# Moving the smoothing products of a quantised feed-forward head from GpSimd to VectorE

## The chip, the cores and the metric
The kernel runs on the 8 cores of one Trainium2 chip. Each core takes one sequence of 256 tokens as two tiles of 128 rows (tile 0 and tile 1); the weights are the same on all cores, and no core talks to another. The metric is the device time of the slowest core in microseconds.

## The reference, cut to what matters
`x` holds 8 sequences of 256 token numbers. A table sum (four contexts), then a four-layer tower (128 wide, a decaying scan and an MLP in each layer) with an output product to 1024 columns, then the head that the change touches:

```python
h = tok(x)                                   # (8, 256, 1024)
h = h + attn(layernorm(h))                   # the tower
h = h + ffn(layernorm(h))                    # the head

def dynamic_quant(x, inv_smooth):            # scale from the largest magnitude of a row
    xs = x.astype(float32) * inv_smooth
    scale = maximum(max(abs(xs), axis=-1, keepdims=True) / 127, 1e-8)
    return clip(round(xs / scale), -127, 127), scale

xb = x.astype(bfloat16)                      # 128 rows x 1024 in a tile
qg, sg = dynamic_quant(xb, inv_gate)
qu, su = dynamic_quant(xb, inv_up)
gate = (qg @ w_gate.T) * sg * s_wgate        # 512 columns
up = (qu @ w_up.T) * su * s_wup
inter = clip(silu(gate) * up, -10, 10).astype(bfloat16)
qi, si = dynamic_quant(inter, inv_inter)
out = (qi @ w_down.T) * si * s_wdown         # 1024 columns
```

## The kernel before
Every engine has its instruction order written out by hand; semaphores tie the engines together. Nothing is planned at run time: an instruction that waits holds all that stands behind it on its engine.

*Up to the head.* The embedding and the tower fill the first 82 us or so. Tile 1 runs one phase behind tile 0. In five of the slots of the tower's loop ScalarE also makes the magnitudes of the smoothing rows (`smoothings`, L445 to L452, 128x512 each): of `inv_g` and `inv_u` into the space of `x_t` (there called `inv_abs`), and of `inv_i`.

*The head, engine by engine.* Index t is the tile, m is 0 for gate and 1 for up, h a half of 512 columns.
- PE: `output_product` (L735) writes the tower's result to PSUM. Later `turn_q(t, m)` transposes the rounded values in 8 blocks (L742), `product(t, m, h)` multiplies with `wg` or `wu` (L753, 8 matmuls of 512 columns for one t and m), `turn_inter` (L761) and `down` (L770) do the last product. PE's order: turn (0,0), product (0,0), turn (0,1), first half of product (0,1), turn (1,0), second half of product (0,1), product (1,0), turn (1,1), product (1,1), turn_inter(0), down(0), turn_inter(1), down(1).
- VectorE (the profile's DVE): statistics of the norm (L1127, L951); `absolute` clears the sign of the bf16 rows `xb` with a mask (L1133) into `xb_abs`; `largest(t, m)` (L1143) multiplies `xb_abs` by the magnitudes of the smoothing row and takes the row's largest value in one instruction, which reads out its result in a short second one; `scale` (L1148) and `inverse` (L1153) make `qs` and `qr`; `quantise` (L1160) scales and rounds the products `xs` for (0,1) and (1,0). Then come `gate_scaled` (L1165), `up_factor` (L1171), `inter_product` (L1177), `inter_clip` (L1181), `inter_abs` (L1133 again), `inter_largest` (L1190), `inter_scale`, `inter_inverse`, `inter_quantise` (L1205, tile 1 alone), and `output` (L1210, L1214).
- GpSimd (POOL): `rstd` (L285, a power) and `head_shift` (L343) for the norm; `smoothed(t, m, h)` (L349) makes the signed products `xs` that are to be rounded, 8 halves in all; `smoothed_inter` (L354) the same for `ixs`; `add_out` (L359) adds the residual to the first half of each tile's output. `POOL_HALVES = (1, 1)` says how many halves of each tile GpSimd adds; VectorE adds the others at L1214.
- ScalarE (ACT): `head_norm` (L462) writes `xb`, `copy_h1` (L468) the residual, `quantise` (L475) rounds (0,0) and (1,1), `copy_turned` (L481) brings the transposes back to SBUF as bf16, `gate_silu` (L486), `quantise_inter(0)` (L498), `copy_inter` (L492). Its order in the middle is: `copy_turned(0, 1)`, `gate_silu(0)`, `copy_turned(1, 0)`, `quantise(1, 1)`, `copy_turned(1, 1)`, `gate_silu(1)`.
- SyncE (SP) sends each half of the output off when its add is done (L239), in the order of tile and half.

So a product by a smoothing row is made twice: signed on GpSimd, to be rounded, and in magnitude on VectorE, to find the largest. Rounding waits for both (`qr_done` and `xs_done`).

Of the kernel before, what the change touches and what calls it, by code (L numbers as in the profile page):

```python
# [32 lines left out]
def tower_kernel(nc, d, out):  # L33
# [29 lines left out]
    with ctx:  # L63
# [66 lines left out]
        xb_abs = sb("xb_abs", [P, TILES, V], BF16)  # L130

        inv_abs = [x_t[:, m, :] for m in range(2)]
# [7 lines left out]
        ib, ib_abs, qi_t = (sb(n, [P, TILES, I], BF16) for n in ("ib", "ib_abs", "qi_t"))  # L140
        inv_i_abs = sb("inv_i_abs", [P, I])
# [30 lines left out]
        def half(x, h):  # L172
            return x[:, h * HALF:(h + 1) * HALF]
# [5 lines left out]
        sums_copied lnw_turned lnw_copied inv_abs_done carry_ready carry_step table_step""".split()  # L179
# [3 lines left out]
        norm3_done turned_last hn_copied h1_done h1_copied shift_done xb_done xb_abs_done xs_done scale_step qr_done  # L183
        rounded turned copied gate_done up_done gs_done sl_done uf_done inter_step ixs_done
# [18 lines left out]
        POOL_HALVES = (1, 1)  # L203
# [17 lines left out]
        def _(sp):  # L221
# [14 lines left out]
            for t in TILE:  # L236
                for h in range(2):
                    sp.wait_ge(s("oo_done", t), h + 1) if h < POOL_HALVES[t] else sp.wait_ge(s("o2_done", t), 1)
                    sp.dma_start(out[t * P:(t + 1) * P, h * HALF:(h + 1) * HALF], half(oo[t][:, :], h))\  # L239
                        .then_inc(s("stored", t), 16)  # L240
# [5 lines left out]
        def _(pool):  # L246
# [99 lines left out]
            def smoothed(t, m, h):  # L346

                pool.wait_ge(s("xb_done", t), h + 1)
                g.tensor_tensor(half(xs[m][t][:, :], h), half(xb[:, t, :], h), half((inv_u if m else inv_g)[:, :], h),  # L349
                                ALU.mult).then_inc(s("xs_done", t), 1)  # L350

            def smoothed_inter(t):
                pool.wait_ge(s("inter_step", t), 2)
                g.tensor_tensor(ixs[:, t, :], ib[:, t, :], inv_i[:, :], ALU.mult).then_inc(s("ixs_done", t), 1)  # L354

# [27 lines left out]
        def _(act):  # L383
# [49 lines left out]
            for k, (bank, _, at, n) in enumerate(weight_groups):  # L433
# [11 lines left out]
            smoothings = [(half(inv_abs[m], h), half(src[:, :], h)) for m, src in enumerate((inv_g, inv_u))  # L445
                          for h in range(2)] + [(inv_i_abs[:, :], inv_i[:, :])]
# [369 lines left out]
        def _(dve):  # L816
# [508 lines left out]
```

## Time and profile before

| what | value |
|---|---|
| time before, median of 3 runs | 125.61 us (124.79 to 127.65) |
| the profiled execution, its own time | 125.49 us |
| its span (slowest core, core 5) | 123.7 us |
| spans of the 8 cores | 121.4, 122.7, 123.4, 122.1, 121.9, 123.7, 121.5, 122.7 us |
| mean granted TensorE clock of the cores | 0.883 to 0.924 of full |

The time is 1.8 us longer than the span, which runs from the first to the last instruction. All starts below are us from the span's start. The granted clock has two levels here, 1.00 (2.4 GHz) and 0.50 (1.2 GHz); a value between is a stretch that holds both.

### The profile page before, as it was taken

Reading aid. Unit: us, or ns where it says so; the run is one execution under the profiler, and the core shown is the slowest. Engines: PE = TensorE matmul, PEld = TensorE weight load, DVE = VectorE, ACT = ScalarE, POOL = GpSimd, SP = SyncE. Lnnn points to the kernel's source line nnn. Section 1 sums busy time; section 2 is a strip of 40 time slices with the busy share of each in tenths; the row PEclk is TensorE's granted clock in tenths of the full one; section 3 lists DMA queues with packets and bytes.
Section 4 is the critical chain, followed back from the end, with each engine's and each line's share of the span. In section 5 each row is a group of like instructions: output and inputs, shape, how many; then the busy total and the mean of one; then the engine's idle time right before and its main releaser. Section 6 shows DMA issues by size and latency. Waiting matters only on the chain.

```text
span 123.7 us, 1544 instructions; the slowest of 8 cores (121.4 to 123.7 us)
## 1 busy us (share of the span) xinstructions
PE 90.3 (73%) x494; PEld 64.3 (52%) x494; DVE 85.5 (69%) x297; ACT 37.5 (30%) x81; POOL 53.6 (43%) x72
## 2 busy tenths in 40 slices
PE   0498537996639977989999999998328816978340
PEld 0492036983239865868878878866022404342110
DVE  2839299029997567767667695634894999468991
ACT  0039403000003211441514414123549506273200
POOL 7797502045754416533132331304979930304250
PEclk9999965579995999999999999999975695599997
DMA  2399999999999700499999800000000000000044
GB/s 30 73 269 237 301 295 336 166 372 252 300 257 121 201 1 0 66 170 143 162 156 167 167 0 5 0 0 0 0 0 0 0 0 0 0 0 8 0 170 170
DMA packets 5769, 14.20 MB, mean 115 GB/s; under 512 B 1536, under 2 KB 1792, under 8 KB 5376
## 3 DMA queue, kind: packets, MB, share of 16 engines
q0 software_dynamic: 1584, 7.34, 27.4%
q1 hardware_dynamic: 3456, 6.69, 20.5%
q10 hardware_dynamic: 720, 0.06, 0.5%
q8 instruction: 4, 0.07, 0.2%
q14 instruction: 5, 0.04, 0.1%
HBM read 16.16 MB, written 1.05 MB: 139 GB/s over the span
## 4 chain that ended last, share of the span: by engine, by line
PE 41%; DVE 32%; DMA 12%; POOL 5%; issue 4%; ACT 2%; DVEq 0%; POOLq 0%
DMA win<-in_win 7%; PE psum L625 6%; PE psum L753 5%; PE psum L638 5%; DMA part<-in_tok_table,tok_rows 5%; PE psum L584 5%; PE psum L565 5%; PE psum L602 4%; DVE part L1143 3%; PE psum L545 3%; DVE xb_abs L1133 3%; DVE part L1210 2%; DVE part L1214 2%; DVE part L1160 2%; DVE n L956 2%
## 5 line engine op out<-in xcount | busy, mean ns | idle before, releaser
L285 POOL TENSOR_TENSOR rs<-mv,half_exp 128x1 f32<-128x1 f32 x22 | 13.1, 603 | 32.3 <-DVE mv L951 32.2
L638 PE MATMUL psum<-w,hid 128*128 128x128 f32 x64 | 9.9, 285 | 0.0
L625 PE MATMUL psum<-z,w 128*128 128x128 f32 x64 | 9.3, 288 | 0.5 <-ACT z L398 0.4
L584 PE MATMUL psum<-rdiag,n 128*128 128x128 f32 x36 | 7.8, 317 | 2.3 <-DVE rdiag L962 2.0
L742 PE MATMUL psum<-ident_half,part 128*128 128x128 f16 x32 | 3.7, 287 | 7.9 <-ACT part L475 4.3
L251 POOL DMA_INDIRECT part<-in_tok_table,tok_rows x8 | 7.9, 988 | 2.4 <-issue 2.4
L638 PEld LDWEIGHTS psum<-w,hid 128*128 128x128 f32 x64 | 8.2, 191 | 1.3 <-ACT hid L403 1.3
L625 PEld LDWEIGHTS psum<-z,w 128*128 128x128 f32 x64 | 7.7, 191 | 1.9 <-ACT z L398 1.8
L294 POOL TENSOR_TENSOR sy<-y,rot 128x128 f32<-128x128 f32 x8 | 4.3, 534 | 9.7 <-ACT y L394 8.3
L742 PEld LDWEIGHTS psum<-ident_half,part 128*128 128x128 f16 x32 | 3.0, 130 | 10.1 <-issue 5.3
L538 PE MATMUL psum<-part,ident 128*128 128x512 f32 x16 | 7.9, 614 | 0.4 <-DMA part<-in_tok_table,tok_rows 0.4
L398 ACT COPY z<-psum 128x128 f32<-128x128 f32 x8 | 2.1, 266 | 19.7 <-PE psum L584 19.7
L354 POOL TENSOR_TENSOR ixs<-ib,inv_i 128x512 f32<-128x512 bf16 x2 | 2.5, 1266 | 11.8 <-DVE ib L1181 11.8
L403 ACT ACTIVATE hid<-psum 128x256 f32<-128x256 f32 x16 | 6.2, 384 | 4.6 <-PE psum L625 4.1
L584 PEld LDWEIGHTS psum<-rdiag,n 128*128 128x128 f32 x36 | 5.4, 188 | 4.2 <-DVE rdiag L962 3.5
L674 PE MATMUL psum<-ident,cols 128*128 128x128 f32 x16 | 3.8, 429 | 4.9 <-DMA lnl<-in_lnl 4.9
L753 PE MATMUL psum<-wg,q_t 128*128 128x512 bf16 x16 | 6.9, 606 | 0.4 <-ACT q_t L481 0.4
L988 DVE TENSOR_TENSOR cy<-y,rot 128x128 f32<-128x128 f32 x8 | 2.9, 360 | 6.0 <-ACT y L394 6.0
L556 PE MATMUL psum<-ident,h 128*128 128x128 f32 x16 | 3.9, 423 | 4.3 <-DVE h L935 4.3
L481 ACT ACTIVATE q_t<-psum,small 128x512 bf16<-128x512 f16 x8 | 5.1, 684 | 5.9 <-PE psum L742 5.9
L946 DVE BATCH_NORM_STATS2 st_row<-psum 128x6 f32<-128x128 f32 x16 | 4.8, 297 | 3.0 <-PE psum L602 2.0
L1143 DVE CUSTOM_DVE_ANT_0 part<-xb_abs,x_t 128x1024 f32<-128x1024 bf16 x4 | 6.5, 1628 | 0.1
(170 smaller groups left out, 229.3 us busy)
## 6 DMA issues: line engine op xcount, KB each, us to landing
w<-in_w SPq DMA_DIRECT2D x8, 256.0 KB, 8.5
wg<-in_wg POOLq DMA_DIRECT2D x1, 1024.0 KB, 10.5
wu<-in_wu POOLq DMA_DIRECT2D x1, 1024.0 KB, 16.5
wd<-in_wd POOLq DMA_DIRECT2D x1, 1024.0 KB, 21.6
out<-part SPq DMA_DIRECT2D x4, 256.0 KB, 2.1
win<-in_win SPq DMA_DIRECT2D x1, 512.0 KB, 8.8
wout<-in_wout SPq DMA_DIRECT2D x1, 512.0 KB, 10.6
inv_g<-in_inv_gate SPq DMA_DIRECT2D x1, 512.0 KB, 10.4
```

The source lines that it names most:

```text
L251: g.indirect_dma_start(part[t][k][:, :], None, d["tok_table"].rearrange("k r v -> (k r) v"), bass.IndirectOffsetOnAxis(ap=tok_rows[:, t * ...
L285: g.tensor_tensor(rs[:, t, :], mv[:, t, 1:2], half_exp[:, 0:1], ALU.pow).then_inc(s("ln_rstd", t), 1)
L403: a.activation(hid[:, t, h * 2 * P:(h + 1) * 2 * P], psum[:, BANK_W1 + h, 0:2 * P], ACT.Silu).then_inc(s("hid_done", t), 1)
L481: a.activation(half(q_t[m][t][:, :], h), halves((PAIR_U if m else PAIR_G) + h), ACT.Identity, bias=minus_offset).then_inc(s("copied", t), 1)
L538: last = t_.matmul(psum[:, PAIR_FIRST[t] + h, :], ident[:, :], half(part[t][k][:, :], h), start=start, stop=stop, skip_group_check=True)
L565: last = t_.matmul(residual(t), x_t[:, t, k * P:(k + 1) * P], win[:, k, :], start=(k == 0), stop=(k == KV - 1))
L584: return t_.matmul(psum[:, bank, 0:P], src[:, t, :], rdiag[:, t, :], start=False, stop=True, skip_group_check=True)
L625: last = t_.matmul(psum[:, BANK_W1 + k // 2, k % 2 * P:(k % 2 + 1) * P], w1[:, l, k * P:(k + 1) * P], z[:, t, :], start=False, stop=True, ...
L638: last = t_.matmul(residual(t), hid[:, t, k * P:(k + 1) * P], w2[:, l, k, :], start=False, stop=(l == LAYERS - 1 and k == KF - 1), skip_gr ...
L742: last = t_.transpose(halves((PAIR_U if m else PAIR_G) + k // 4)[:, (k % 4) * P:(k % 4 + 1) * P], rounded_halves(xs[m][t][:, :], k), ident ...
L753: last = t_.matmul(psum[:, (BANK_UP if m else BANK_GATE)[t], :], q_t[m][t][:, k * P:(k + 1) * P], (wu if m else wg)[:, k, :], start=(k == ...
L1143: v.tensor_tensor_reduce(od[t][:, :], xb_abs[:, t, :], inv_abs[m], 1.0, 0.0, ALU.mult, ALU.max, amax[:, t, m:m + 1]).then_inc(s("scale_ste ...
```

## The change
VectorE makes the signed smoothing products by itself (`smoothed` and `inter_smoothed`, tensor_tensor) and takes the largest magnitude from those products with one `tensor_reduce` that applies the absolute value. GpSimd makes no products; the sign masks, the magnitudes of the smoothing rows on ScalarE and their tiles are gone. Order on VectorE: `gate_scaled(0)` goes from behind `scale(1, 0)` to behind `largest(1, 1)`, `gate_scaled(1)` from ahead of `inter_largest(0)` to behind it. `POOL_HALVES` becomes `(2, 0)`: GpSimd adds both halves of tile 0's output, VectorE both of tile 1's, each right behind its L1210.

```diff
-        POOL_HALVES = (1, 1)
+        POOL_HALVES = (2, 0)
@@ SyncE
-                    sp.wait_ge(s("oo_done", t), h + 1) if h < POOL_HALVES[t] else sp.wait_ge(s("o2_done", t), 1)
+                    sp.wait_ge(s("oo_done", t), h + 1) if h < POOL_HALVES[t] \
+                        else sp.wait_ge(s("o2_done", t), h - POOL_HALVES[t] + 1)
@@ GpSimd
             head_shift(0)
-            pool.wait_ge(s("loaded_ffn"), 16 * len(ffn_loads))
-            smoothed(0, 0, 0)
-            smoothed(0, 0, 1)
-            smoothed(0, 1, 0)
             head_shift(1)
-            smoothed(0, 1, 1)
-            for m in range(2):
-                for h in range(2):
-                    smoothed(1, m, h)
-            smoothed_inter(0)
-            smoothed_inter(1)
             add_out(0)
             add_out(1)
@@ ScalarE
-                if n == FIRST_STEADY:
-                    act.wait_ge(s("loaded_ffn"), 16 * len(ffn_loads))
-                if n < FIRST_STEADY + len(smoothings):
-                    a.activation(*smoothings[n - FIRST_STEADY], ACT.Abs).then_inc(s("inv_abs_done"), 1)
@@ quantise on ScalarE and on VectorE
-                act.wait_ge(s("xs_done", t), 2 * m + 2)
-                dve.wait_ge(s("xs_done", t), 2 * m + 2)
@@ VectorE
-            def absolute(t):
-                for h in range(2):
-                    dve.wait_ge(s("xb_done", t), h + 1)
-                    clear_sign(half(xb_abs[:, t, :], h), half(xb[:, t, :], h)).then_inc(s("xb_abs_done", t), 1)
+            def smoothed(t, m):
+                if m:
+                    tt(xs[1][t][:, :], xb[:, t, :], inv_u[:, :], ALU.mult).then_inc(s("xs_done", t), 1)
+                else:
+                    for h in range(2):
+                        dve.wait_ge(s("xb_done", t), h + 1)
+                        tt(half(xs[0][t][:, :], h), half(xb[:, t, :], h), half(inv_g[:, :], h), ALU.mult)\
+                            .then_inc(s("xs_done", t), 1)
 
             def largest(t, m):
-                dve.wait_ge(s("xb_abs_done", t), 2)
-                v.tensor_tensor_reduce(od[t][:, :], xb_abs[:, t, :], inv_abs[m], 1.0, 0.0, ALU.mult, ALU.max,
-                                       amax[:, t, m:m + 1]).then_inc(s("scale_step", t), 1)
+                dve.wait_ge(s("xs_done", t), m + 2)
+                v.tensor_reduce(amax[:, t, m:m + 1], xs[m][t][:, :], mybir.AxisListType.X, ALU.max,
+                                apply_absolute_value=True).then_inc(s("scale_step", t), 1)
@@
-            def inter_abs(t):
+            def inter_smoothed(t):
                 dve.wait_ge(s("inter_step", t), 2)
-                clear_sign(ib_abs[:, t, :], ib[:, t, :]).then_inc(s("inter_step", t), 1)
+                tt(ixs[:, t, :], ib[:, t, :], inv_i[:, :], ALU.mult).then_inc(s("inter_step", t), 1)
             def inter_largest(t):
-                v.tensor_tensor_reduce(half(od[t][:, :], 0), ib_abs[:, t, :], inv_i_abs[:, :], 1.0, 0.0, ALU.mult,
-                                       ALU.max, imax[:, t, :]).then_inc(s("inter_step", t), 1)
+                v.tensor_reduce(imax[:, t, :], ixs[:, t, :], mybir.AxisListType.X, ALU.max,
+                                apply_absolute_value=True).then_inc(s("inter_step", t), 1)
@@ VectorE, output
-                if POOL_HALVES[t] < 2:
-                    dve.wait_ge(s("od_done", t), 2)
-                    tt(half(oo[t][:, :], 1), half(od[t][:, :], 1), half(h0[:, t, :], 1), ALU.add)\
-                        .then_inc(s("o2_done", t), 1)
+                    if h >= POOL_HALVES[t]:
+                        dve.wait_ge(s("od_done", t), h + 1)
+                        tt(half(oo[t][:, :], h), half(od[t][:, :], h), half(h0[:, t, :], h), ALU.add)\
+                            .then_inc(s("o2_done", t), 1)
@@ VectorE, the order
-            dve.wait_ge(s("inv_abs_done"), 5)
-            absolute(0)
+            dve.wait_ge(s("loaded_ffn"), 16 * len(ffn_loads))
+            smoothed(0, 0)
             largest(0, 0)
             scale(0, 0)
             inverse(0, 0)
             head_stats(1, 0)
             head_stats(1, 1)
             aggregate(1, LN_HEAD, 2)
+            smoothed(0, 1)
             largest(0, 1)
             scale(0, 1)
             inverse(0, 1)
             quantise(0, 1)
-            absolute(1)
+            smoothed(1, 0)
             largest(1, 0)
             scale(1, 0)
-            gate_scaled(0)
             inverse(1, 0)
             quantise(1, 0)
+            smoothed(1, 1)
             largest(1, 1)
+            gate_scaled(0)
             scale(1, 1)
             inverse(1, 1)
             up_factor(0)
             inter_product(0)
             inter_clip(0)
-            inter_abs(0)
+            inter_smoothed(0)
+            inter_largest(0)
             gate_scaled(1)
-            inter_largest(0)
```

## Rows read from the trace of the kernel before

**Rows 1.** The page: the chain that ended last, by engine.
```profile
PE 41%; DVE 32%; DMA 12%; POOL 5%; issue 4%; ACT 2%; DVEq 0%; POOLq 0%
```
**Rows 2.** The same chain in order of time (start, us, what), the head.
```profile
96.69 2.35 DVE xb_abs L1133 x2
```
**Rows 3.** VectorE's timeline, core 5 (start, us, engine, line, operation).
```profile
86.65 0.29 DVE L1133 TENSOR_SCALAR xb_abs<-xb 128x512 uint16<-128x512 uint16 x1 [1.77 <-ACT xb L462]
88.14 2.06 DVE L1143 CUSTOM_DVE_ANT_0 part<-xb_abs,x_t 128x1024 f32<-128x1024 bf16 x1
...
90.44 0.16 DVE L1153 RECIPROCAL qr<-qs 128x1 f32<-128x1 f32 x1
...
91.97 1.16 DVE L1143 CUSTOM_DVE_ANT_0 part<-xb_abs,x_t 128x1024 f32<-128x1024 bf16 x1
...
93.17 0.15 DVE L1148 TENSOR_SCALAR qs<-amax 128x1 f32<-128x1 f32 x1
...
95.11 1.57 DVE L1160 TENSOR_SCALAR part<-part,qr,small 128x1024 f32<-128x1024 f32 x1 [1.59 <-POOL part L349]
...
101.25 0.74 DVE L1165 SCALAR_TENSOR_TENSOR gs<-psum,qs,s_g 128x512 f32<-128x512 f32 x1
...
102.09 0.81 DVE L1160 TENSOR_SCALAR part<-part,qr,small 128x1024 f32<-128x1024 f32 x1
...
111.88 0.69 DVE L1177 TENSOR_TENSOR it<-psum,uf 128x512 f32<-128x512 f32 x1 [0.26 <-PE psum L753]
...
113.39 1.53 DVE L1190 CUSTOM_DVE_ANT_0 part<-ib_abs,inv_i_abs 128x512 f32<-128x512 bf16 x1
...
119.81 1.20 DVE L1214 TENSOR_TENSOR part<-part,h 128x512 f32<-128x512 f32 x1
```
**Rows 4.** GpSimd's timeline, core 5.
```profile
92.13 1.40 POOL L285 TENSOR_TENSOR rs<-mv,half_exp 128x1 f32<-128x1 f32 x1 [0.91 <-DVE mv L951]
...
97.67 2.38 POOL L349 TENSOR_TENSOR part<-xb,inv_u 128x512 f32<-128x512 bf16 x2
...
119.20 1.26 POOL L359 TENSOR_TENSOR part<-part,h 128x512 f32<-128x512 f32 x1 [1.29 <-DVE part L1210]
```
**Rows 5.** PE's timeline, core 5.
```profile
93.48 3.57 PE L753 MATMUL psum<-wg,q_t 128*128 128x512 bf16 x8 [0.44 <-ACT q_t L481]
96.84 1.06 PE L742 MATMUL psum<-ident_half,part 128*128 128x128 f16 x8
98.34 1.02 PE L753 MATMUL psum<-wu,q_t 128*128 128x512 bf16 x4 [0.44 <-ACT q_t L481]
102.96 1.04 PE L742 MATMUL psum<-ident_half,part 128*128 128x128 f16 x8 [3.60 <-DVE part L1160]
...
105.50 3.29 PE L753 MATMUL psum<-wg,q_t 128*128 128x512 bf16 x8
...
109.88 1.89 PE L753 MATMUL psum<-wu,q_t 128*128 128x512 bf16 x8 [0.65 <-ACT q_t L481]
```
**Rows 6.** ScalarE's timeline, core 5.
```profile
58.93 0.27 ACT L398 COPY z<-psum 128x128 f32<-128x128 f32 x1 [2.73 <-PE psum L584]
...
102.02 0.63 ACT L486 ACTIVATE sl<-gs 128x512 f32<-128x512 f32 x1 [3.25 <-DVE gs L1165]
103.61 1.27 ACT L481 ACTIVATE q_t<-psum,small 128x512 bf16<-128x512 f16 x2 [0.96 <-PE psum L742]
```
**Rows 7.** VectorE's operations by form: count, busy us, mean ns.
```profile
L928 DVE TENSOR_TENSOR part<-part,part 128x1024 f32<-128x1024 f32 x1 | 1.2, 1226 | 2.4 <-DMA part<-in_tok_table,tok_rows 2.4
```
**Rows 8.** Stretches of core 5: PEclk is the granted clock.
```profile
101.00:102.00 1.00, 0.00 (x0) 0.00 (x0) 0.97 (x5) 0.00 (x0) 0.00 (x0) 0.75 0.00 0
...
108.00:109.00 1.00, 1.00 (x10) 0.62 (x9) 0.17 (x1) 0.00 (x0) 0.31 (x1) 0.84 0.00 0
```
**Rows 9.** The same of core 2.
```profile
102.00:103.00 1.00, 0.00 (x0) 0.00 (x0) 0.96 (x3) 0.53 (x1) 0.00 (x0) 1.00 0.00 0
```
**Rows 10.** Timeline of core 2: its last add on VectorE.
```profile
120.21 0.69 DVE L1214 TENSOR_TENSOR part<-part,h 128x512 f32<-128x512 f32 x1
```

More of the change, by code:

```diff
@@ L129, in tower_kernel @@
         xb = sb("xb", [P, TILES, V], BF16)
-        xb_abs = sb("xb_abs", [P, TILES, V], BF16)
-        inv_abs = [x_t[:, m, :] for m in range(2)]
         xs = [[part[t][m] for t in TILE] for m in range(2)]
@@ L139, in tower_kernel @@
         gs, sl, uf, it, ixs = (sb(n, [P, TILES, I]) for n in ("gs", "sl", "uf", "it", "ixs"))
-        ib, ib_abs, qi_t = (sb(n, [P, TILES, I], BF16) for n in ("ib", "ib_abs", "qi_t"))
-        inv_i_abs = sb("inv_i_abs", [P, I])
+        ib, qi_t = (sb(n, [P, TILES, I], BF16) for n in ("ib", "qi_t"))
         BANK_TURN1, BANK_TURN3 = 2, 3
@@ L178, in tower_kernel @@
         size_ready radius_ready powers_ready first_table tables_done diag_ready spread_split bias_moved win_summed
-        sums_copied lnw_turned lnw_copied inv_abs_done carry_ready carry_step table_step""".split()
+        sums_copied lnw_turned lnw_copied carry_ready carry_step table_step""".split()
         each = """first_done last_summed summed centred h0_turned x_copied projected hres_ready
@@ L182, in tower_kernel @@
         vr_done vi_done conv_added turn3_done z_done w1_done hid_done w2_done
-        norm3_done turned_last hn_copied h1_done h1_copied shift_done xb_done xb_abs_done xs_done scale_step qr_done
-        rounded turned copied gate_done up_done gs_done sl_done uf_done inter_step ixs_done
+        norm3_done turned_last hn_copied h1_done h1_copied shift_done xb_done xs_done scale_step qr_done
+        rounded turned copied gate_done up_done gs_done sl_done uf_done inter_step
         i_rounded turned_i copied_i down_done od_done oo_done o2_done
@@ L344, in head_shift @@
                     .then_inc(s("shift_done", t), 1)
[L346 to L354, printed above, removed]
             def add_out(t):
@@ L444, in _ @@
             conv_silu(1, 0)
-            smoothings = [(half(inv_abs[m], h), half(src[:, :], h)) for m, src in enumerate((inv_g, inv_u))
-                          for h in range(2)] + [(inv_i_abs[:, :], inv_i[:, :])]
             for n in range(FIRST_STEADY, LAST_SLOT):
                 slot(*phases(n), n == FIRST_STEADY)
-                if n == FIRST_STEADY:
-                    act.wait_ge(s("loaded_ffn"), 16 * len(ffn_loads))
-                if n < FIRST_STEADY + len(smoothings):
-                    a.activation(*smoothings[n - FIRST_STEADY], ACT.Abs).then_inc(s("inv_abs_done"), 1)
             def last_input(t):
@@ L496, in quantise_inter @@
                 act.wait_ge(s("inter_step", t), 6)
-                act.wait_ge(s("ixs_done", t), 1)
                 a.activation(ixs[:, t, :], ixs[:, t, :], ACT.Identity, bias=round_up, scale=qir[:, t, :])\
@@ L1203, in inter_quantise @@
                 dve.wait_ge(s("inter_step", t), 6)
-                dve.wait_ge(s("ixs_done", t), 1)
                 ts(ixs[:, t, :], ixs[:, t, :], qir[:, t, :], round_up, ALU.mult, ALU.add).then_inc(s("i_rounded", t), 1)
@@ L1261, in _ @@
             inter_clip(1)
-            inter_abs(1)
+            inter_smoothed(1)
             inter_largest(1)
```

2 lines of the change are left out of this document (removed).

## The prediction
> **What bounds the kernel now.** I read the page, the chain that ended last, and then each engine's timeline from 82 us on. The page's chain gives PE 41% and DVE 32% [rows 1]; the change touches only the head, so the chain in order of time matters more. It passes there through a GpSimd product, VectorE's rounding behind it, two sign masks, and then PE's products. The reader is to see durations that cannot be the instructions' own [rows 2]: the same instruction of `largest` takes 2.06 us at 88.14 and 1.16 us at 91.97 [rows 3]. The long one lies wholly beside GpSimd's products, the short one beside none. The masks' 2.35 us for a pair compare with 0.29 us for one half alone [rows 2, 3], and GpSimd multiplied from 94.98 to 100.05 (the last pair is in [rows 4]). Rounding takes 1.57 us beside a product, 0.81 us without [rows 3]. So VectorE loses about 0.9 us in each of two passes (the second is (1,0)'s), 0.8 us in rounding (0,1) and 1.8 us in the masks to its neighbour, and rounding (0,1) also waits 1.59 us for GpSimd's product (the row at 95.11, [rows 3]).
>
> VectorE's losses reach the end in this way. PE finishes the first half of product (0,1) at 99.36 and stands idle 3.60 us for VectorE's rounding of (1,0) [rows 5]. The granted clock falls in that gap: 0.75 over the microsecond from 101 is a fall at 101.5 [rows 8]. PE then works from 102.96, at the lower level until 108.3 (0.84 over the microsecond from 108 [rows 8]), without a pause: turn, half product, product (1,0) at 105.50, turn, product (1,1) at 109.88 [rows 5]. `inter_product(1)` at 111.88 waits for it, and VectorE's own row runs from there to the last add, which ends at 121.01 [rows 3].
>
> **The change, part by part.**
> *ScalarE's magnitudes.* Five instructions go from the tower's slots. ScalarE stood idle 2.73 us before its next copy all the same [rows 6], and nobody waits for them: nothing. They would cost their length only if that idle time were gone. The load that they waited for is now awaited by VectorE; it landed before the first of them, at about 50 us.
>
> *VectorE's row to `gate_scaled(0)`.* A product of 1024 columns from SBUF costs 1.23 us, one of 512 columns 0.69 us [rows 7, 10]. The reduction has no row here. Its nearest is today's `largest` without a neighbour, 1.20 us from its start to that of the scale (91.97 to 93.17, [rows 3]). I take 1.20. The ends are 0.60 (two elements at a time, as rounding's 0.81 us for 1024 columns suggests some instructions do) and 2.27 (half that speed). Scale and inverse take 0.38 us with their hops (0.15 and 0.16 busy), rounding 0.81 us [rows 3]. GpSimd now runs two little instructions per tile.
> - From 86.65, when `xb` comes: products (0,0) in halves 1.38, reduction 1.20, scale: the inverse starts at 89.42 instead of 90.44, 1.0 us sooner. The statistics of tile 1 stand between it and the next large instruction, 1.53 us (90.44 to 91.97, [rows 3]): 90.95.
> - (0,1): 1.23 + 1.20 + 0.38 + rounding 0.81 = 3.62 us: 94.57. Its products lie beside tile 1's power; that took 1.40 us beside `largest` (GpSimd had its result 0.4 us behind `largest`'s end, [rows 3, 4]) and does so again behind the product. So tile 1's `xb` comes 1.0 us sooner than before, well ahead of 94.57. Rounding (0,1) is ready before PE is through with product (0,0).
> - (1,0): 1.38 + 1.20 + 0.38 + 0.81 = 3.77 us: 98.34. This rounding ended at 102.90 before [rows 3], so PE's gap of 3.60 us goes, and the second half of product (0,1) ends near 99.9 at full clock. That is no gain yet, for the next link is late.
> - (1,1): products 1.23 + reduction 1.20: `gate_scaled(0)` starts at 100.77. It was at 101.25, because it stood ahead of these passes [rows 3]. Instructions back to back overlap by 0.07 us (rounding begins at 102.09, its successor at 102.82), four times, 0.3 us in all: 100.5.
>
> VectorE's own work grows, and the saved contention pays for it; 0.8 us of gain are left at this point.
>
> *ScalarE and PE behind it.* ScalarE holds `copy_turned(1, 0)` behind `gate_silu(0)`, and this behind `gate_scaled(0)`. That is 0.74 + 0.63 us and half a copy of 0.68 + 0.14 us to PE's start [rows 3, 6]: product (1,0) starts at 102.7. Before, PE's own queue had it at 105.50: 2.8 us sooner. But PE is idle from 99.9 to 102.7, 2.8 us, and before the clock fell 2.1 us into the idle time from 99.36 [rows 5, 8]. I take it that it falls again. Product (1,0) then lasts 3.36 us (93.48 to 96.84) instead of 3.13 (105.50 to 108.63) [rows 5]; the turn (1,1) is at the lower clock, so its first half comes 0.25 us later (1.06 against 0.61 us for eight). Product (1,1) starts at 107.6, and with the rise 5.4 us behind PE's restart, as before, at 108.1, it loses 0.25 us. `inter_product(1)` comes at 109.9, 2.0 us sooner.
>
> *The last chain.* Mask and `inter_largest` cost 0.32 us and 1.58 us to the scale, with the GpSimd product beside them [rows 3]; a product of 0.69 + 0.02 and a reduction of 0.72 come to 1.43: 0.47 us saved. Its reduction is bounded by 0.4 and 1.3 us, by the ends above.
>
> *The last adds.* VectorE drops one add of tile 0 and gets one more of tile 1. GpSimd's second add for tile 0 runs to 3.3 us behind the end of `inter_quantise(1)` (two results of 0.7 us, then 1.27 more from 2.0). VectorE has the first result of tile 1 at 2.7 us (down's first half at 2.0 us behind it, plus 0.7 us) and adds it. An add of 0.69 us alone [rows 10] takes 1.20 us here, for GpSimd's add at 119.20 ends at 120.46 and VectorE's 0.55 us later [rows 3, 4]. So: 3.3 + 0.55, then 0.7 for the second result and 0.69 for its add make 5.2 us. Before, it is 121.01 − 115.91 = 5.1 us. I book a loss of 0.1 us; the bounds are −0.6 and +0.5.
> The Trainium skill ("SBUF — State Buffer", Who interferes with whom) states that a VectorE instruction with two SBUF inputs contends with a GpSimd instruction that reads SBUF, and that `tensor_reduce` never does on this chip. By that rule the wait stays in the sum; without any contention the sum would end 0.5 us sooner, at 122.6. [Rows 3, 4] agree for the add; no row here has the reduction.
>
> *Sum.* 2.0 + 0.47 − 0.1 = 2.4 us off the profiled execution: 125.49 − 2.4 = 123.1 us (span 121.3 us and 1.8 us around it). The profiled execution is 0.1 us under the median, so both bases serve. This is −1.9%.
> Of the reduction the Trainium skill ("VectorE: DVE Perf Modes", Rules for kernel authors) says to expect the plain rate, as "it's the slowest DVE op", and to consider restructuring; with the N + 151 cycles at 0.96 GHz that the same page gives for an f32 add (its section on the TRN2 errata), an estimate of 1.22 us, the sum would be about 0.1 us later, 123.2. What speaks for the change is that today's fused instruction at 1.16 us has the same rate.
>
> **The rivals.**
> 1. *The clock stays up through PE's short gap.* For it: the gap is 2.8 us and not 3.60, and the fall came only 2.1 us into the last. On core 2, whose PE stood idle in the same place, it was still at 1.00 when core 5's had long fallen [rows 9]. Product (1,0) then takes about 1.8 us, the turn 0.6 us, product (1,1) starts at 105.8, `inter_product(1)` at 107.8: 4.1 us sooner instead of 2.0. Time 121.0. Against it: the time is the slowest of 8 cores, and one core with a low clock among the late ones suffices.
> 2. *The clock stays low through product (1,1) as well*, as PE starts again with less work behind it. 8 matmuls at the lower level take 3.4 instead of 1.7 us, 0.25 of which is booked: 1.4 us more, 124.5. Against it: the clock rose 5.4 us into the work before.
> 3. *The reduction is slow, and the change loses.* Place: the four reductions ahead of `gate_scaled(0)`, behind which ScalarE's copy (1,0) and with it product (1,0) stand; the last one of tile 1, half as wide, stands in the last chain. Each microsecond more in a reduction so costs 4.5 us. The gain of 2.4 us is gone from 2.4 / 4.5 = 0.53 us more, a reduction of 1.7 us, and from there on the kernel is slower than before. At half speed (2.27 us) it is 4.5 × 1.07 = 4.8 us more: 127.9. For it: no row has a `tensor_reduce`, and its way of taking a magnitude may cost a second pass. Against it: statistics and the fused instruction go at about one element a cycle.
>
> **How the numbers follow.** Forecast 0.60 (its own range 122.2 to 124.0), rival 1 0.21, rival 2 0.11, rival 3 0.08. The range reaches from rival 1 and the fast end of the reduction (0.60 us less in each, 4.5 × 0.60 = 2.7 us, 120.4), taken together as 120.6, to a little over rival 2, 124.9. A measurement can tell about 2% (2.5 us, so 123.1) from no change. The forecast lies on that line, so half of it counts as faster: 0.30 + 0.21 = 0.51. Rival 3 lies on the other line (128.1): half of it is slower, 0.04, half the same. Same: 0.30 + 0.11 + 0.04 = 0.45. Slower: 0.04.
>
> **What would show it.** In the changed profile: halves of the smoothing at 0.7 us and whole ones at 1.2; reductions near 1.2 us; `gate_scaled(0)` near 100.5 and product (1,0) near 102.7 in core 5's time (14 and 16 us behind the first smoothing); an idle gap on PE ahead of product (1,0) with the clock falling in it; VectorE without gaps from the first smoothing to `gate_scaled(0)`; an add of tile 1 stretched to over 1 us beside GpSimd's. The prediction is wrong if the reductions differ from 1.2 us by more than 0.3, if the clock in that gap stays at 1.00 on the slowest core, or if the chain behind `gate_scaled(0)` isn't ScalarE's copy.

## The result and the profile after
The changed kernel takes 122.13 us (median of 4 runs, 121.2 to 122.74) against 125.78 us for the kernel before (4 runs): a ratio of 0.9696, 95% interval 0.9642 to 0.975, 3.65 us less. The forecast was 123.1 us. The same kernel measured again later had 122.84 against 125.84 us, 0.979 (0.9726 to 0.9854): faster both times, but the second interval reaches past 0.98, so a gain of 2% is sure in the first measurement alone. The profiled execution has 121.2 us and a span of 119.4 us on core 5, again 1.8 us apart. Of these 4.3 us less span, 1.2 us arose before the head: `xb` came at 84.60 us instead of 85.77 us, for a reason that point 1 below treats.

The page of the changed kernel: busy times, and the chain by engine.
```profile
PE 86.8 (73%) x494; PEld 62.0 (52%) x494; DVE 83.7 (70%) x293; ACT 34.8 (29%) x76; POOL 40.4 (34%) x62
...
PE 42%; DVE 35%; DMA 7%; POOL 6%; issue 5%; ACT 3%; DVEq 0%; POOLq 0%
```
VectorE's timeline, core 5, answers to [rows 3].
```profile
85.48 1.29 DVE L1107 TENSOR_TENSOR part<-xb,inv_g 128x512 f32<-128x512 bf16 x2 [1.77 <-ACT xb L433]
86.81 1.22 DVE L1113 TENSOR_REDUCE amax<-part 128x1 f32<-128x1024 f32 x1
...
89.78 1.16 DVE L1103 TENSOR_TENSOR part<-xb,inv_u 128x1024 f32<-128x1024 bf16 x1
...
96.31 0.81 DVE L1129 TENSOR_SCALAR part<-part,qr,small 128x1024 f32<-128x1024 f32 x1
97.04 1.22 DVE L1103 TENSOR_TENSOR part<-xb,inv_u 128x1024 f32<-128x1024 bf16 x1
98.29 1.22 DVE L1113 TENSOR_REDUCE amax<-part 128x1 f32<-128x1024 f32 x1
99.42 0.74 DVE L1134 SCALAR_TENSOR_TENSOR gs<-psum,qs,s_g 128x512 f32<-128x512 f32 x1
...
108.14 0.69 DVE L1146 TENSOR_TENSOR it<-psum,uf 128x512 f32<-128x512 f32 x1 [0.26 <-PE psum L722]
...
114.60 0.90 DVE L1182 TENSOR_TENSOR part<-part,h 128x512 f32<-128x512 f32 x1
115.42 0.74 DVE L1178 SCALAR_TENSOR_TENSOR part<-psum,qis,s_d 128x512 f32<-128x512 f32 x1
116.19 0.69 DVE L1182 TENSOR_TENSOR part<-part,h 128x512 f32<-128x512 f32 x1
```
The reader is to see that no instruction up to `gs` is stretched any more: reductions take 1.22 us each, products of 1024 columns 1.16 and 1.22 us, rounding 0.81 us. Only the row at 114.60 is stretched, by GpSimd's two adds below.

GpSimd's timeline, core 5, answers to [rows 4].
```profile
89.95 1.40 POOL L282 TENSOR_TENSOR rs<-mv,half_exp 128x1 f32<-128x1 f32 x1 [5.38 <-DVE mv L920]
...
112.45 2.49 POOL L346 TENSOR_TENSOR part<-part,h 128x512 f32<-128x512 f32 x2 [20.74 <-DVE part L1178]
```
PE's and ScalarE's timelines, core 5, answer to [rows 5, 6].
```profile
97.64 1.03 PE L722 MATMUL psum<-wu,q_t 128*128 128x512 bf16 x4
101.55 3.31 PE L722 MATMUL psum<-wg,q_t 128*128 128x512 bf16 x8 [2.89 <-ACT q_t L451]
104.65 0.91 PE L711 MATMUL psum<-ident_half,part 128*128 128x128 f16 x8
106.15 1.89 PE L722 MATMUL psum<-wu,q_t 128*128 128x512 bf16 x8 [0.59 <-ACT q_t L451]
```
```profile
100.20 0.63 ACT L456 ACTIVATE sl<-gs 128x512 f32<-128x512 f32 x1 [4.29 <-DVE gs L1134]
100.73 1.25 ACT L451 ACTIVATE q_t<-psum,small 128x512 bf16<-128x512 f16 x2
```
Stretches of the changed kernel, core 5 (the last three columns: granted clock, DMA share, GB/s), answer to [rows 8].
```profile
100.00:101.00 1.00, 0.00 (x0) 0.00 (x0) 0.53 (x4) 0.80 (x2) 0.00 (x0) 1.00 0.00 0
101.00:102.00 1.00, 0.45 (x2) 0.22 (x3) 0.97 (x2) 1.00 (x3) 0.00 (x0) 0.93 0.00 0
...
105.00:106.00 1.00, 0.56 (x7) 0.38 (x5) 0.87 (x3) 0.68 (x2) 0.00 (x0) 0.86 0.00 0
```
The chain behind `gs` is as the page says: `gs`, `sl`, the copy, product (1,0) with 2.89 us of idle PE ahead of it, and a clock that falls at 101.9, just behind PE's restart, and is back at 105.3 (0.86 over the microsecond from 105).

**A common zero.** The cores come to the head at times 2 to 4 us apart, so all that follows is counted from the first product on VectorE in the changed kernel, 0.88 us behind the start of ScalarE's first `xb` (85.48 against 84.60; before, 86.65 against 85.77, the first mask). By that zero the cores of one kernel agree within 0.04 us, except where the granted clock differs and in the two runs with a range or a mark of about: with products left on GpSimd, two cores are 0.2 us ahead of the value given. Read from the timelines of the 8 cores of each profiled execution (us):

| kernel | `gate_scaled(0)` | product (1,0) starts | `inter_product(1)` | last add ends | median, ratio to before |
|---|---|---|---|---|---|
| before | 14.6 | 18.85 | 24.3 (2 cores), 25.2 to 25.5 | 33.8 to 34.7 | 125.6 to 125.9 |
| changed | 13.95 | 16.07 | 21.05 (6 cores), 22.6 (2) | 29.8, 31.3 | 122.13, 0.970 |
| changed again | 13.95 | 16.07 | 21.05 (1), 22.4 to 22.7 (6), 23.45 (1) | 29.8, 31.2 to 32.2 | 122.84, 0.979 |
| GpSimd busy | 17.05 | 19.17 | 24.1 (1), 25.4 to 25.9 | 32.9, 34.1 to 34.6 | 126.17 (1 run) |
| products moved alone | 11.65 | 14.69 | 21.07 | 29.97 | 122.18, 0.966 (0.959 to 0.974) |
| products left on GpSimd (about) | 14.65 | 16.77 | 21.7 | 30.5 | 122.08, 0.968 (0.961 to 0.976) |
| gate (0) back | 10.5 | 13.55 | 20.37 | 29.1 | 121.32, 0.960 (0.952 to 0.969) |
| filler on PE | 13.95 | 16.07 | 21.04 | 29.8 | 121.63, 0.966 (0.960 to 0.971) |
| adds shared as before | 13.95 | 16.07 | 21.05 (3), 22.7 (5) | 29.7, 31.4 | 122.9 (1 run) |
| both gates moved | 10.5 | 13.55 | 19.83 | 28.57 | 121.13, 0.960 (0.951 to 0.970) |
| up products on GpSimd | 12.1 to 12.3 | 14.2 to 14.4 | 19.15 to 19.35 | 28.0 | 119.8, 0.949 (0.942 to 0.957) |
| the same, both gates moved | 9.47 | 12.50 | 18.03 | 26.77 | 118.84, 0.948 (0.937 to 0.959) |

### The profile page after: what moved, and what is told of

It reads as the page before. It is cut to its first block, busy times and chain, and to the rows that moved or that the text cites. A ratio compares the mean times of both kernels' runs of the same rounds, so it can differ in the third digit from the quotient of the medians.

```text
span 119.4 us, 1520 instructions; the slowest of 8 cores (116.4 to 119.4 us)
## 1 busy us (share of the span) xinstructions
PE 86.8 (73%) x494; PEld 62.0 (52%) x494; DVE 83.7 (70%) x293; ACT 34.8 (29%) x76; POOL 40.4 (34%) x62
## 3 DMA queue, kind: packets, MB, share of 16 engines
q0 software_dynamic: 1584, 7.34, 29.8%
## 4 chain that ended last, share of the span: by engine, by line
PE 42%; DVE 35%; DMA 7%; POOL 6%; issue 5%; ACT 3%; DVEq 0%; POOLq 0%
PE psum L594 7%; DMA part<-in_tok_table,tok_rows 7%; PE psum L607 6%; PE psum L553 5%; PE psum L722 4%; PE psum L534 4%; DVE amax L1113 4%; PE psum L571 4%; PE psum L514 3%; POOL part L248 3%; PE psum L525 2%; DVE part L1107 2%; DVE n L925 2%; DVE part L1103 2%; DVE st_row L915 2%
## 5 line engine op out<-in xcount | busy, mean ns | idle before, releaser
L346 POOL TENSOR_TENSOR part<-part,h 128x512 f32<-128x512 f32 x2 | 2.5, 1269 | 20.7 <-DVE part L1178 20.7
L722 PE MATMUL psum<-wg,q_t 128*128 128x512 bf16 x16 | 6.4, 572 | 3.5 <-ACT q_t L451 3.5
L525 PE MATMUL psum<-ident,h 128*128 128x128 f32 x16 | 3.2, 352 | 4.2 <-DVE h L904 4.2
L643 PEld LDWEIGHTS psum<-ident,cols 128*128 128x128 f32 x16 | 3.5, 330 | 5.2 <-issue 5.2
L711 PE MATMUL psum<-ident_half,part 128*128 128x128 f16 x32 | 3.2, 259 | 3.9 <-ACT part L445 3.2
```

The lines of the kernel that those rows point to most:

```text
L525: last = t_.transpose(psum[:, PAIR_EMBED + h, k * P:(k + 1) * P], h0[:, t, b * P:(b + 1) * P], ident[:, :])
L643: last = t_.matmul(psum[:, bank, l * C:(l + 1) * C], src[:, l:l + 1].to_broadcast([P, P]), ident[:, :], start=(l == 0), stop=(l == n - 1), ...
L711: last = t_.transpose(halves((PAIR_U if m else PAIR_G) + k // 4)[:, (k % 4) * P:(k % 4 + 1) * P], rounded_halves(xs[m][t][:, :], k), ident ...
L722: last = t_.matmul(psum[:, (BANK_UP if m else BANK_GATE)[t], :], q_t[m][t][:, k * P:(k + 1) * P], (wu if m else wg)[:, k, :], start=(k == ...
```

## The experiments
The theory: in the head GpSimd's products stretched VectorE's instructions; with them gone VectorE's row is shorter although it holds more work, and PE's product (1,0) now starts when `gate_scaled(0)` has passed through ScalarE. The rivals: the long durations were the instructions' own; the one-pass reduction is what pays; the new order pays.

**Is it the neighbour?** The changed kernel, with products on GpSimd that nobody uses.
```diff
             head_shift(0)
+            pool.wait_ge(s("loaded_ffn"), 16 * len(ffn_loads))
+            unused_product(0, 0, 0)
+            unused_product(0, 0, 1)
+            unused_product(0, 1, 0)
             head_shift(1)
+            unused_product(0, 1, 1)
+            for m in range(2):
+                for h in range(2):
+                    unused_product(1, m, h)
```


> The changed kernel, with GpSimd making the eight half products of before again, into space that nobody reads, in the old order; the waits of VectorE are those of the changed kernel, so only the neighbour's work is added. Times are counted from the first smoothing product on VectorE. Theory (the neighbour stretches VectorE's instructions): gate_scaled(0), now 13.9 us behind that product on every core, comes 2.5 to 4 us later; the products of 512 columns (0.69 us) and rounding (0,1) (0.81 us) are stretched to over 1.1 us and 1.5 us; the reductions, which read one tile, stay at 1.22 us. Rival A (any VectorE instruction is stretched): the reductions take about 2 us beside it. Rival B (the long durations of before were the fused instruction's and the masks' own): nothing changes, gate_scaled(0) stays at 13.9 us.

VectorE's timeline of this run, core 5, and GpSimd's.
```profile
87.64 2.26 DVE L1123 TENSOR_TENSOR part<-xb,inv_g 128x512 f32<-128x512 bf16 x2 [1.77 <-ACT xb L449]
89.94 1.22 DVE L1129 TENSOR_REDUCE amax<-part 128x1 f32<-128x1024 f32 x1
...
95.75 0.81 DVE L1145 TENSOR_SCALAR part<-part,qr,small 128x1024 f32<-128x1024 f32 x1
96.47 3.22 DVE L1123 TENSOR_TENSOR part<-xb,inv_g 128x512 f32<-128x512 bf16 x2
99.73 1.22 DVE L1129 TENSOR_REDUCE amax<-part 128x1 f32<-128x1024 f32 x1
```
```profile
87.69 3.24 POOL L358 TENSOR_TENSOR x_t<-xb,inv_g 128x512 f32<-128x512 bf16 x2 [0.96 <-ACT xb L449]
90.88 1.16 POOL L358 TENSOR_TENSOR x_t<-xb,inv_u 128x512 f32<-128x512 bf16 x1
...
95.92 3.23 POOL L358 TENSOR_TENSOR win<-xb,inv_g 128x512 f32<-128x512 bf16 x2
99.10 2.73 POOL L358 TENSOR_TENSOR hid<-xb,inv_u 128x512 f32<-128x512 bf16 x2
```
`gate_scaled(0)` moves from 13.95 to 17.05 us, and with it the kernel's whole gain is gone (126.17 us in one run). The 3.1 us are 2.26 − 1.29 and 3.22 − 1.28 in the two pairs of products and 0.2 us in a rounding (1.01 us). The loss is mutual: GpSimd's pairs take 3.24 us here, 2.28 us where VectorE stands idle or reduces (below). Both reductions beside GpSimd stay at 1.22 us, so rival A falls as well as rival B. One number was off: rounding (0,1) kept its 0.81 us and was not stretched to over 1.5. It was not free of the neighbour: it runs from 95.75 to 96.56, a half product of GpSimd ends at 95.96 (the rows overlap a little), and GpSimd's next pair starts at 95.92. Two rows of GpSimd in the kernel before, core 5, can be set beside it.
```profile
86.69 2.43 POOL L349 TENSOR_TENSOR part<-xb,inv_g 128x512 f32<-128x512 bf16 x2 [0.96 <-ACT xb L462]
...
94.98 2.73 POOL L349 TENSOR_TENSOR part<-xb,inv_g 128x512 f32<-128x512 bf16 x2
```
The mask of 0.29 us, which the prediction calls one "alone", started at 86.65, 0.04 us ahead of the first of these pairs; the rounding of 1.57 us started at 95.11, 0.13 us behind the second. Of these three instructions the two that started ahead of GpSimd's pair kept their length, and the one that started behind it was stretched. No run tries the order of starts by itself.

**The move alone.** The kernel before; only the maker of the products changes.
```diff
@@ GpSimd
-            smoothed(0, 0, 0)
-            smoothed(0, 0, 1)
...
-            smoothed_inter(1)
@@ VectorE
             absolute(0)
+            smoothed(0, 0)
             largest(0, 0)
```


> The kernel before with one part of the change alone: VectorE makes the products, GpSimd none; masks, the fused multiply-and-maximum, ScalarE's magnitudes, the old place of gate_scaled and one added half per tile all stay. Theory (the gain is GpSimd's leaving): inter_product(1) comes 21.9 us behind VectorE's first head instruction (25.2 before, 21.0 to 22.7 changed), the kernel is 3.0 to 3.5 us faster than before, the fused instruction takes 1.16 us all four times and the masks 0.29 us. Rival (the one-pass reduction is what pays): VectorE now has masks, products and the fused pass to do, some 6 us more of its own, and the kernel is no faster than before.

VectorE's timeline of this run, core 5.
```profile
97.00 0.29 DVE L1123 TENSOR_SCALAR xb_abs<-xb 128x512 uint16<-128x512 uint16 x1 [0.20 <-ACT xb L452]
97.20 1.29 DVE L1136 TENSOR_TENSOR part<-xb,inv_g 128x512 f32<-128x512 bf16 x2
98.41 1.22 DVE L1146 CUSTOM_DVE_ANT_0 part<-xb_abs,x_t 128x1024 f32<-128x1024 bf16 x1
```
The masks take 0.29 us and the fused instruction 1.22 us (1.16 expected) in the old kernel's own code. `inter_product(1)` comes at 21.07 us on all cores (21.9 expected, 0.8 us too late) and the time is 122.18 us: 3.7 us less (3.0 to 3.5 expected), with masks, magnitudes and the fused pass all in place. The rival that the one-pass reduction pays falls as the sole cause.

**The reduction without the move.** The changed kernel with the eight halves back on GpSimd; the new order, the new split of the adds and the products of `inter` on VectorE stay.
```diff
@@ GpSimd
+            smoothed(0, 0, 0)
+            smoothed(0, 0, 1)
...
@@ VectorE
-            smoothed(0, 0)
             largest(0, 0)
```


> The changed kernel with another part alone: GpSimd makes the eight half products of 1024 columns as before, and VectorE only reduces and rounds them (the half-wide inter products stay on VectorE). Theory (reductions don't suffer from GpSimd, rounding does, and GpSimd's products at 1.2 us a half are about as fast as VectorE is with both passes): gate_scaled(0) at 14.8 us instead of 13.9, the kernel 0.5 to 1.5 us slower than the changed one and still about 2.5 us faster than before. Rival (GpSimd at work costs VectorE whatever it does): gate_scaled(0) at 17 us or later and no gain on before.

VectorE's timeline of this run, core 0, and GpSimd's.
```profile
88.65 1.22 DVE L1116 TENSOR_REDUCE amax<-part 128x1 f32<-128x1024 f32 x1 [4.20 <-POOL part L355]
...
97.05 1.21 DVE L1116 TENSOR_REDUCE amax<-part 128x1 f32<-128x1024 f32 x1
```
```profile
86.27 2.28 POOL L355 TENSOR_TENSOR part<-xb,inv_g 128x512 f32<-128x512 bf16 x2 [0.96 <-ACT xb L446]
...
96.54 2.73 POOL L355 TENSOR_TENSOR part<-xb,inv_u 128x512 f32<-128x512 bf16 x2
```
VectorE waits 4.20 us for GpSimd and still gets to `gate_scaled(0)` at 14.65 us (14.8 expected), since neither engine stretches the other while VectorE reduces. Its two roundings beside GpSimd are stretched, as expected: 1.64 and 1.14 us on this core, against 0.81. 122.08 us: within the noise of the change's own time, not the 0.5 to 1.5 us slower that I expected. PE's gap is 1.63 us on seven cores and 0.60 us on one, and product (1,0) ran at full clock on all 8 cores, which makes up for 0.7 us of later `inter_product(1)`. So the gain comes with the move alone and also without it; what the two kernels share is that VectorE has no product, mask or fused instruction beside a GpSimd product, where the kernel before lost most.

**The new place of the gate.**
```diff
             scale(1, 0)
+            gate_scaled(0)
             inverse(1, 0)
             quantise(1, 0)
             smoothed(1, 1)
             largest(1, 1)
-            gate_scaled(0)
```


> The changed kernel with one line moved back: gate_scaled(0) stands behind scale(1, 0) on VectorE as before. Theory (in the changed kernel product (1,0) waits for ScalarE's copy, which stands behind gate_silu(0) and this behind gate_scaled(0)): product (1,0) starts 13.7 us behind the first smoothing instead of 16.07, PE's idle gap of 2.9 us ahead of it goes and with it the low clock, so that product (1,0) takes 1.9 us on all cores; inter_product(1), 21.05 us (full clock) or 22.6 us (low), comes at 20.4 us, then bound by VectorE's own row. Slowest core 1 to 2 us faster than the changed kernel, 4.5 to 5.5 us faster than before. Rival (the gap is hidden by other work, or VectorE's delayed quantise(1, 0) eats it): no change against the changed kernel, 3.6 us against before.

PE's timeline of this run, core 6.
```profile
100.63 1.03 PE L722 MATMUL psum<-wu,q_t 128*128 128x512 bf16 x4
101.49 1.89 PE L722 MATMUL psum<-wg,q_t 128*128 128x512 bf16 x8
```
Product (1,0) at 13.55 us (13.7 expected) without a gap, 1.89 us long on all 8 cores, `inter_product(1)` at 20.37 us (20.4 expected). The median is 0.8 us under the changed kernel's first time and 1.5 us under its second, on other chips; the ratio intervals of the first overlap (0.952 to 0.969 and 0.964 to 0.975), so of the time itself I claim only that it isn't slower. The cause is read from the traces: PE's gap and with it the low clock are gone. The change's move of `gate_scaled(0)` thus costs 0.7 us on a core at full clock, 2.3 us on one where the clock falls.

**Does the idle gap bring the clock down?** Eight matmuls into a bank that is free then.
```diff
             product(0, 1, 1)
+            filler(8)
             product(1, 0, 0)
```


> The changed kernel with eight matmuls more on PE, whose result nobody reads, in the idle gap ahead of product (1,0) (it writes a bank that product (1,1) starts anew later; the output is the reference's). Times from the first smoothing product on VectorE. Theory (the changed kernel's late cores, 22.6 us to inter_product(1) instead of 21.05, are those on which the clock falls because PE stands idle 2.9 us): with the gap cut to about 1.2 us, product (1,0) takes 1.9 us and inter_product(1) comes at 21.05 us on all 8 cores; the median is 0 to 1 us below the changed kernel's. Rival (the clock falls for another reason): two or three of the 8 cores stay at 22.6 us, or more, as PE is busier.

PE's timeline of this run, core 0.
```profile
100.76 1.89 PE L730 MATMUL psum<-wg,q_t 128*128 128x512 bf16 x8
103.81 1.89 PE L722 MATMUL psum<-wg,q_t 128*128 128x512 bf16 x8 [1.16 <-ACT q_t L451]
```
All 8 cores have 21.04 us, with the slowest at 29.8 us to the end. The clock's fall belongs to the idle gap: of the 24 cores of the three profiled executions with the same gap (the changed kernel twice, and the adds shared as before) it fell on 14, here on none. The filler also gives PE more work; but the gap of 1.63 us below, without a filler, brought no fall either. The median, 121.63 us, lies 0.5 and 1.2 us under the changed kernel's two, and its interval overlaps that of the first, so the times alone don't show it.

**The adds.**
```diff
-        POOL_HALVES = (2, 0)
+        POOL_HALVES = (1, 1)
```


> The changed kernel with the added halves shared as before: GpSimd one half of each tile, VectorE the other (POOL_HALVES (1, 1)). Theory (the shared adds collide in either order, so the new split is worth nothing): from the end of inter_quantise(1) to the end of the last add 5.1 us, against 5.16 us in the changed kernel. Rival (the new split pays, as VectorE has only tile 1's adds in the end): 5.6 us or more.

VectorE's timeline of this run, core 6, the end.
```profile
117.28 1.20 DVE L1182 TENSOR_TENSOR part<-part,h 128x512 f32<-128x512 f32 x1
```
From `inter_quantise(1)` to the last add 5.11 us, in the changed kernel 5.16: the split is worth nothing either way. In the changed kernel GpSimd's adds end at 114.94 and VectorE's at 115.50, 0.56 us behind, as forecast.

**What the gates hide next.** With gate (0) back, also:
```diff
             inter_product(0)
+            gate_scaled(1)
             inter_clip(0)
             inter_smoothed(0)
             inter_largest(0)
-            gate_scaled(1)
```


> The kernel with gate_scaled(0) back behind scale(1, 0), and also gate_scaled(1) moved up, right behind inter_product(0). Theory (that kernel was bound by VectorE's row, in which 0.44 us of waiting for gate_silu(1) stood): inter_product(1) at 19.95 us instead of 20.37, 0.4 us off. Rival (PE is next): product (1,1) ends too late, 20.3 us.

19.83 us (19.95 expected), 0.54 us sooner than with gate (0) alone: VectorE's row was the bound. The medians (121.13 and 121.32 us, on two chips) can't tell that apart: the cores' arrival at the head varies by more.

**Sharing the products without a collision.** Both gates moved, and:
```diff
@@ GpSimd
+            def smoothed_up(t):
+                pool.wait_ge(s("xs_done", t), 2)
+                for h in range(2):
+                    g.tensor_tensor(half(xs[1][t][:, :], h), half(xb[:, t, :], h), half(inv_u[:, :], h), ALU.mult)\
+                        .then_inc(s("xs_done", t), 1)
@@ VectorE
-            smoothed(0, 1)
-            smoothed(1, 1)
```


> Both gates moved as in the run before, and GpSimd makes the up products (m = 1) of both tiles, each behind VectorE's gate products, so that they lie beside VectorE's reductions and statistics, which were not stretched beside GpSimd. Theory (contention depends on what VectorE does at the time, not on whether GpSimd works): the reductions stay at 1.22 us, no product of VectorE's is stretched beyond 0.7 us, VectorE's row gets 2.4 us shorter, and inter_product(1) comes near 17.6 us, then bound by PE; the time 2 to 3 us below the kernel with both gates moved. Rival (GpSimd at work costs VectorE about what it takes off it): inter_product(1) at 19.5 us or later.

VectorE's timeline of this run, core 6, and GpSimd's.
```profile
88.99 1.22 DVE L1119 TENSOR_REDUCE amax<-part 128x1 f32<-128x1024 f32 x1
...
95.80 1.22 DVE L1119 TENSOR_REDUCE amax<-part 128x1 f32<-128x1024 f32 x1
...
98.70 1.21 DVE L1119 TENSOR_REDUCE amax<-part 128x1 f32<-128x1024 f32 x1
```
```profile
89.11 2.28 POOL L356 TENSOR_TENSOR part<-xb,inv_u 128x512 f32<-128x512 bf16 x2 [2.36 <-DVE part L1113]
92.13 0.55 POOL L282 TENSOR_TENSOR rs<-mv,half_exp 128x1 f32<-128x1 f32 x1 [0.74 <-DVE mv L929]
```
118.84 us, 0.948 of the kernel before: 18.03 us to `inter_product(1)` (17.6 expected, 0.4 us too early). GpSimd multiplies beside VectorE's reductions and statistics and neither is stretched; the power `rs` is back from 1.40 to 0.55 us, as no VectorE product lies beside it. This is the fastest version here and beats both kernels: its interval lies below those of the changed kernel.

**How much of that is the sharing, and was the first gain chance?** On one chip, the changed kernel again, and the shared products with the gates where the change has them.

> The changed kernel once more, on the chip of this call, to set its time beside the next run and to see on how many cores the clock falls. Theory (the head gives 3.0 us on a core whose clock falls ahead of product (1,0), 4.5 us on others, the tower nothing): 122 us, 3 to 4 us under the kernel before; inter_product(1) at 21.05 us behind the first smoothing on the cores at full clock and at 22.6 us on the others, none between; gate_scaled(0) at 13.95 us on all. Rival (part of the first gain was chance): under 2.5 us.

PE's timeline of the changed kernel, repeated, core 6.
```profile
101.62 3.57 PE L722 MATMUL psum<-wg,q_t 128*128 128x512 bf16 x8 [2.89 <-ACT q_t L451]
...
106.49 2.40 PE L722 MATMUL psum<-wu,q_t 128*128 128x512 bf16 x7 [0.44 <-ACT q_t L451]
```
3.0 us under the kernel before, at the lower end of what was expected, with the low clock on seven cores; on core 6 it lasted into product (1,1) and cost 0.8 us more (23.45 us). I had expected none beyond 22.6 us and none between the two values; the seven have 22.4 to 22.7 us apart from that one.

> The changed kernel, both gates where the change put them, and GpSimd makes the up products of both tiles behind VectorE's gate products. Theory (VectorE's row up to gate_scaled(0) sets the start of product (1,0) through ScalarE): gate_scaled(0) at 11.5 us instead of 13.95, product (1,0) at 13.65 instead of 16.07, PE's gap ahead of it about 1 us, so no low clock; inter_product(1) at 18.6 us against 18.03 with the gates moved too; 119.4 us, 2.5 us under the changed kernel. Rival (without the moved gates the sharing gains nothing, as GpSimd's products get in VectorE's way): inter_product(1) at 20.5 us or later.

VectorE's timeline of that run, core 7.
```profile
97.40 1.24 DVE L1135 TENSOR_SCALAR part<-part,qr,small 128x1024 f32<-128x1024 f32 x1
98.56 1.21 DVE L1119 TENSOR_REDUCE amax<-part 128x1 f32<-128x1024 f32 x1
```
119.8 us, 3.0 us under the changed kernel on the same chip. On cores at full clock `inter_product(1)` comes 1.7 to 1.9 us sooner; the rest is the low clock, which the changed kernel had on seven cores there. `gate_scaled(0)` comes at 12.1 to 12.3 us and not at 11.5: 0.4 us of the 0.6 are the row at 97.40, a rounding beside GpSimd's pair (95.81 to 98.09), 1.24 instead of 0.81 us. With the gates moved, `gate_scaled(0)` stands ahead of this rounding, which then starts 2.12 us into GpSimd's pair, 0.17 us ahead of its end, and keeps 0.81 us. PE's gap of 1.63 us brought no low clock on any core.

## Why the prediction was right, and where it was off
1. *ScalarE's magnitudes cost nothing*: right. From the first `z` copy of the tower to the first `xb` it is 44.08 us on core 0 before (39.45 to 83.53) and 44.09 us in the changed kernel (39.24 to 83.33). What differed is when the cores come to that first copy. The latest `xb` starts at 86.22 us before, at 85.24 us in the changed kernel's profile and at 86.14 in its repetition, so that part of the first gain isn't the change's; why it varies was not tried.
2. *VectorE's row*: `gate_scaled(0)` 13.95 us behind the first product; 13.85 forecast (100.5 − 86.65). The reduction takes 1.22 us and 1.25 or 1.26 us to the scale, 1.20 taken. Rounding (1,0) ends at 11.64 us; forecast 11.69.
The Trainium skill ("VectorE: DVE Perf Modes", Rules for kernel authors) calls it the slowest VectorE operation; here it costs what a product of the same width costs, 1.22 us for 1024 columns, which agrees with the plain rate that the page states.
3. *ScalarE and PE behind it*: product (1,0) at 16.07 us; 16.05 forecast. This is the link that set the end, and the run with the gate moved back shows it.
4. *The clock*: this step failed in part. The fall was forecast inside the gap. On the slowest core the clock stayed at 1.00 through the whole gap and fell just behind it (101.9 us, PE back at 101.55). The prediction named that as a sign of being wrong ("if the clock in that gap stays at 1.00 on the slowest core"), and by its letter the sign is there; the low clock over product (1,0), on which the sum rests, came all the same. The size of the term was off too. As the fall was late, product (1,0) and the turn behind it start 3.10 us apart and not 3.36. And the text has the rise 5.4 us behind PE's restart, as on core 5 before; on core 5 it now came 3.7 us behind it (105.3), so turn (1,1) was partly and product (1,1) wholly at full clock, which is 0.3 us more. `inter_product(1)` was 2.6 us sooner (25.23 to 22.66) and not 2.0: the term "2.0" is mis-sized by 0.6 us, and that puts 125.49 us at 122.5. That the low clock can be shorter was there to be read on core 2 of the kernel before, low from 103.5 to 106.9:
```profile
103.00:104.00 1.00, 0.59 (x6) 0.59 (x7) 1.00 (x2) 0.10 (x1) 0.00 (x0) 0.73 0.00 0
...
106.00:107.00 1.00, 1.00 (x4) 0.39 (x3) 0.71 (x2) 0.45 (x1) 0.00 (x0) 0.56 0.00 0
```
The repeated run had one core on which the gain was 1.8 us.
5. *Rival 1* (the clock stays up): the case of six cores of eight in the profiled execution, at 21.05 us, 4.1 us sooner than before as its text has it; but the slowest core was one of the other two. *Rival 2* in part on one core of the repetition. *Rival 3* (a slow reduction) falls with 1.22 us.
6. *The last chain*: 3.58 us from `inter_product(1)` to the end of `inter_quantise(1)` against 4.03: 0.45 us saved, 0.47 forecast. *The last adds*: 5.16 us, forecast 5.2, against 5.10 before. The stretched add took 0.90 us and not over 1.
The Trainium skill ("SBUF — State Buffer", Who interferes with whom) has contention for two SBUF inputs on VectorE beside a reading GpSimd, and none for `tensor_reduce`: the runs agree on both, with a pair of products at 2.26 and 3.22 us beside GpSimd against 1.29 us, and 1.22 us for the reductions.
7. *The sum*: 2.57 + 0.45 − 0.06 = 2.96 us in the head of core 5, measured; forecast 2.4. 125.49 − 2.96 = 122.5 us; the remaining 0.4 us to the median is of the size of what differs ahead of the head. The median, 122.13 us, lies just outside the forecast's own range (122.2 to 124.0) and inside the whole one; the repeated 122.84 us lies in both. That the forecast of −1.9%, on the line of what can be told from no change, became a clear 3.0% is owed to the 0.6 us of point 4 and to the earlier arrival at the head, which nobody forecast: that part was luck.

What the forecast did not see: it took the move of `gate_scaled(0)` as given and didn't ask what it costs (0.7 to 2.3 us), nor that the gain of each part alone would be about the whole.

## What to carry to other kernels
Compare the same instruction with itself across the timeline: 2.06 and 1.16 us for one form point at a neighbour, and then ask what VectorE is doing at the time, not how much GpSimd works. Put GpSimd's two-input work beside VectorE's reductions and PSUM statistics, which weren't stretched here, and VectorE's products, masks and roundings elsewhere: that was worth 3 us more here than taking all of it off GpSimd, in part because PE's gap became too short to bring the clock down. And when an engine's row gets shorter, look for what stands behind a short instruction on another engine's queue: `gate_scaled(0)` is 0.74 us long, and its place decided when PE starts and whether its clock holds.

## What the runs showed of the hardware
- Products on VectorE and GpSimd at the same time stretch both: a VectorE pair of 512 columns took 1.29 us alone, 2.26 and 3.22 us beside GpSimd; a GpSimd pair 2.28 us alone, 3.24 us beside VectorE's products. Side by side they are little better than one behind the other: 1.29 + 2.28 = 3.57 us against 3.24.
- VectorE instructions that read one tile are stretched beside GpSimd's products too, if they aren't reductions: a rounding of 128x1024 f32 took 0.81 us alone and 1.57 (before), 1.64 and 1.14 (products left on GpSimd) and 1.24 us (up products on GpSimd) beside them; a pair of masks 2.42 us at 96.61 before, against 0.29 us for one when the products were moved.
- A `tensor_reduce` with the absolute value, 128x1024 f32, takes 1.22 us with or without GpSimd beside it.
- After 3.5 to 3.9 us of idle PE, before the change, the clock fell on all 8 cores; after 2.9 us it fell on 14 of 24 cores, in the gap (core 6 of the repetition, at 100.7) or just behind the restart (core 5 of the changed kernel, 101.9 against 101.55); after gaps of 1.2 us (filler) and 1.6 us (up products on GpSimd) it fell on none of 8 each. With GpSimd busy, PE has two gaps of 2.0 to 3.1 us and 1.6 to 2.9 us one behind the other, and product (1,0) was slowed on seven cores; these 8 are not among the 24. The clock came back 3.4 us later on core 5 (101.9 to 105.3) and 6.8 us later (100.7 to 107.6) on core 6 of the repetition, whose two stretches with both levels are these:
```profile
100.00:101.00 1.00, 0.00 (x0) 0.00 (x0) 0.53 (x4) 0.73 (x2) 0.00 (x0) 0.87 0.00 0
...
107.00:108.00 1.00, 0.85 (x4) 0.36 (x4) 0.53 (x1) 1.00 (x2) 0.00 (x0) 0.72 0.06 16
```
Before the change core 5 was low for 6.8 us in the same place (101.5 to 108.3, [rows 8]), core 2 for 3.4 us. What decides between the two lengths was not tried.
